# Linear attention, queries' pass: another order of projection and output product, two tiles to an operation

## The chip, the cores and the metric

The kernel runs on one core of one Trainium2 chip. The metric is the device time of one execution in microseconds (us), as the median of several runs. Engines: PE is TensorE (matrix products and transposes), PEld its weight loads, DVE is VectorE, ACT is ScalarE, POOL is GpSimd, SP issues DMAs.

## The reference, cut to what matters

The whole program is a graph network of two layers over 6250 nodes with 256 channels: layer norms, a graph convolution, a hyperbolic mixer, two mixtures of experts and an edge attention. The change touches one part of the second layer, the linear attention. In the reference, cut:

```
qkv = (x @ Wqkv.T + bqkv)  ->  q, k, v of 8 heads with 32 channels
v1 = concat([1, v]);  vN = v1 / N
qn = normalise(q * scale) * (scale * temperature);  kn = normalise(k) * scale
kv_mod = einsum('hni,hnj,hne->hije', kn, kn, vN)
kv     = einsum('hnd,hne->hde', kn, vN);  vsum = sum(vN)
y = A * einsum('hni,hnj,hije->hne', qn, qn, kv_mod) + scale**2 * einsum('hnd,hde->hne', qn, kv) + scale**4 * vsum
y_norm, y = y[..., :1], y[..., 1:]
out = (y / y_norm) @ Wproj.T + bproj
```

`y_norm` is the denominator, the rest of `y` the numerator. `out` is added to the rows that the layer works on.

## The kernel before

The program works through its phases one after the other, each in a block that begins and ends with a barrier over all engines. The linear attention (`linear_phases`) has two passes over the 49 tiles of 128 rows. The first sums over keys and values into `Sn` (numerators) and `Sd` (denominators). The second, the queries' pass, is the one that changes. It takes two tiles, a pair, at a time: 24 pairs and one last single tile. A loop holds two pairs; the first and last pairs stand outside of it.

Each engine has its own list of work, and they wait for each other by counting semaphores (`projected`, `rowed`, `squared`, `norms`, `roots`, `ready`, `turned`, `evacuated`, `met`, `divided`, `out_done`, `added`). `after(turn, n)` is the pair n later. An engine works its list strictly as written here; nothing reorders it. For one pair, with heads in two halves (`hf`, four heads each) and two tiles (`t`):

- ACT `copy` (L1755) brings the columns of X of the pair into `xs`; PE `project` (L1812) multiplies them with the weights into `pqp`, one tile after the other through the same half bank; DVE `take` (L1887) adds the bias and writes `row`.
- ACT `square` (L1761), DVE `measure` (L1895, the sum over a head), ACT `root` (L1766), then DVE three small operations (L1922 to L1924) and `normalised` (L1525 to L1528), which writes the normalised row twice side by side (`twice`) and the linear and squared terms (`extra`, whose last column holds ones).
- DVE `features` (L1520, `pair_features`) multiplies channels by shifted channels, four heads at a time, into `feat`: four such operations for a pair.
- PE `turn_over` (L1826, L1829) transposes one set (one half of one tile: four heads by way of the two banks of `pt`, then the extra terms by way of `px`); ACT `evacuate` (L1775, L1777) copies each into `fT` and `xT`.
- PE `meet` (L1840, L1843) multiplies with `Sn` and `Sd` for one half of both tiles: 80 records that write four groups of 32 rows; numerators go to `pN`, denominators to `pD`, turn by turn.
- DVE `divide` (L1905 reciprocal, L1906 product) writes `oT`. PE `finish` (L1852) multiplies `oT` with the output weights into the other half of `pqp`, one tile after the other; DVE `finish` (L1913, L1914) adds the bias and adds the result to `kept_X`.

The order of work in one turn before: PE turns over the first half, projects the next pair, meets the first half, turns over and meets the second half, and finishes the pair. DVE does, tile by tile, the normalisation and the first half's features of the pair, then `divide` of the second half of the pair before and its `finish`, then the second half's features, `take` and `measure` of the next pair, and `divide` of the first half. ACT evacuates the two sets of the first half, then copies, squares and takes roots for the next pair, then evacuates the second half.

Of the kernel before, what the change touches and what calls it, by code (L numbers as in the profile page):

```python
# [27 lines left out]
P = 128  # L28
N = 6250
D = 256  # L30
# [1460 lines left out]
def linear_phases(nc, k, a, dst):  # L1491
# [6 lines left out]
    with ExitStack() as es:  # L1498
# [11 lines left out]
        twice = s.sb("twice", [P, 2, H1, 2 * D1])  # L1510
        extra = s.sb("extra", [P, 2, H1, XW])
# [3 lines left out]
        def pair_features(out, b, h0, h1):  # L1515

            t = twice[:, b]
# [4 lines left out]
        def normalised(chain, b, x, factor):  # L1522

            f3 = x.rearrange("p (h c) -> p h c", c=D1)
            chain(nc.vector.tensor_tensor(twice[:, b, :, 0:D1], f3, factor.unsqueeze(2).to_broadcast((P, H1, D1)), ALU.mult))  # L1525
            chain(nc.vector.tensor_copy(twice[:, b, :, D1:], twice[:, b, :, 0:D1]))
            nc.vector.tensor_copy(extra[:, b, :, 0:D1], twice[:, b, :, 0:D1])
            chain(nc.vector.tensor_tensor(extra[:, b, :, D1:2 * D1], twice[:, b, :, 0:D1], twice[:, b, :, D1 // 2:D1 // 2 + D1], ALU.mult))  # L1528

        es2 = ExitStack()  # L1530
        with es2:
            s2 = Scope(nc, es2, "kv")
            row = s2.sb("row", [P, 2, 2 * D])
# [10 lines left out]
            with nc.Block() as block:  # L1544
# [86 lines left out]
                def _(dve):  # L1631
# [7 lines left out]

                    def take(turn):  # L1640
# [9 lines left out]
                    def tile(turn, t, more=True):  # L1650
# [11 lines left out]
                        normalised(chain, b, row[:, b, 0:D], nrm[:, b, 1, :])  # L1662
                        pair_features(feat[:, b, 0:4].rearrange("p h (d c) -> p h d c", c=D1), b, 0, 4).then_inc(featured.sem, 1)
                        if more:
                            take(after(turn, 1))
                        pair_features(feat[:, b, 4:8].rearrange("p h (d c) -> p h d c", c=D1), b, 4, 8).then_inc(featured.sem, 1)
# [55 lines left out]
        with es2:  # L1722
            s2 = Scope(nc, es2, "q")
            row = s2.sb("row", [P, 2, D])
            feat = s2.sb("feat", [P, 2, 4, (PD - 1) * D1])
# [12 lines left out]
            copied, projected, rowed, squared, norms, roots, ready, out_done, added = (Count(s2.sem(n), c) for n, c in (  # L1738
                ("copied", 1), ("projected", 2), ("rowed", 2), ("squared", 2), ("norms", 2), ("roots", 2), ("ready", 4), ("out_done", 2), ("added", 2)))
            turned, evacuated = Count(s2.sem("turned"), 20), Count(s2.sem("evacuated"), 20)  # L1740
            met, divided = Count(s2.sem("met"), 2), Count(s2.sem("divided"), 2)

            def sets(tiles):

                return [(hf, t) for hf in range(2) for t in range(tiles)]

            with nc.Block() as block:
                @block.scalar
                def _(act):
# [3 lines left out]
                    def copy(turn, t, n):  # L1753
                        projected.wait(act, after(turn, -1), 2)
                        nc.scalar.activation(xs[:, :, 0:n * P], k.XT[:, :, bass.ds(t * P, n * P) if turn[0] is not None else slice(t * P, (t + n) * P)],  # L1755
                                             ACT.Copy).then_inc(copied.sem, 1)

                    def square(turn, n):
                        for t in range(n):
                            rowed.wait(act, turn, t + 1)  # L1760
                            nc.scalar.activation(sq[:, t], row[:, t], ACT.Square).then_inc(squared.sem, 1)  # L1761

                    def root(turn, n):
                        for t in range(n):
                            norms.wait(act, turn, t + 1)
                            nc.scalar.activation(nrm[:, t, 1, :], nrm[:, t, 0, :], ACT.Sqrt).then_inc(roots.sem, 1)  # L1766

                    def evacuate(turn, hf, t):
                        for h in range(5):
                            n = (hf * 2 + t) * 5 + h + 1  # L1770
                            turned.wait(act, turn, n)
# [8 lines left out]
                    def batch(turn, tile, n=2, more=2):  # L1780
                        for j, (hf, t) in enumerate(sets(n)):
                            evacuate(turn, hf, t)
                            if n < 2 and j == 0:
                                evacuated.wait(act, turn, 5)
                                act.sem_inc(evacuated.sem, 5)
                            if j == n - 1 and more:
                                copy(after(turn, 1), tile + 2, more)
                                square(after(turn, 1), more)
                                root(after(turn, 1), more)

                    copy((None, 0), 0, 2)
                    square((None, 0), 2)
                    root((None, 0), 2)
                    with act.Fori(0, PAIRS // 2 - 1) as i:
                        batch((i, 0), i * 4)
                        batch((i, 1), i * 4 + 2)
                    batch((None, PAIRS - 2), NT - 5)
                    batch((None, PAIRS - 1), NT - 3, more=1)
                    batch((None, PAIRS), NT - 1, 1, 0)

                @block.tensor
                def _(pe):
                    for x in (projected, turned, met, out_done):
                        x.open(pe)

                    def project(turn, n):
# [7 lines left out]
                        if n < 2:  # L1814
                            projected.wait(pe, turn, 1)
                            pe.sem_inc(projected.sem, 1)

                    def turn_over(turn, hf, t):
                        ready.wait(pe, turn, hf * 2 + t + 1)
                        j = t  # L1820
                        for h in range(5):
                            n = (hf * 2 + t) * 5 + h + 1
                            evacuated.wait(pe, turn, n - 5 if h == 4 else (n - 2 if h >= 2 else n - 3))
                            if h < 4:
                                for c in range(NCH):
                                    last = nc.tensor.transpose(pt[:, h % 2, c * P:(c + 1) * P], feat[:, j, h, c * P:(c + 1) * P], k.ident[:])  # L1826
                            else:
                                for x in range(4):
                                    last = nc.tensor.transpose(px[0:XW, x * P:(x + 1) * P], extra[:, t, 4 * hf + x], k.ident[:])  # L1829
                            last.then_inc(turned.sem, 1)  # L1830

                    def meet(turn, hf, n):
                        evacuated.wait(pe, turn, (hf * 2 + n - 1) * 5 + 5)
# [13 lines left out]
                    def finish(turn, n):  # L1847
                        divided.wait(pe, turn, 2)
                        for t in range(n):
# [5 lines left out]
                    def batch(turn, n=2, more=2):  # L1855
                        for t in range(n):
                            turn_over(turn, 0, t)
                        if n < 2:
                            turned.wait(pe, turn, 5)
                            pe.sem_inc(turned.sem, 5)  # L1860
# [3 lines left out]
                        for t in range(n):  # L1864
# [4 lines left out]
                    project((None, 0), 2)  # L1869
                    with pe.Fori(0, PAIRS // 2 - 1) as i:  # L1870
                        batch((i, 0))
# [1403 lines left out]
```

## Time and profile before

| what | value |
|---|---|
| median of 3 runs | 10447.95 us (10446.92 to 10461.34) |
| the profiled execution | 10451.04 us |
| its span | 10449.4 us |
| mean granted clock of TensorE over the span | 0.894 of full speed |
| queries' pass, window 4532.00 to 5456.00 | 924.00 us: PE busy 667.87, DVE 500.53, ACT 299.53, granted clock 0.84 |

The span is what the trace covers, from the first to the last instruction; the execution's own time lies a little above it. Busy times of different engines overlap, so they don't add up to the span.

### The profile page before, as it was taken

The numbers are of one execution on the slowest core, as the hardware profiler recorded it, in microseconds if no ns is written. First come the engines' busy times: TensorE is split into PE (matmuls) and PEld (weight loads), VectorE is DVE, ScalarE is ACT, GpSimd is POOL, SyncE is SP. The second block draws the span as 40 slices with busy tenths as digits, with TensorE's granted clock in tenths as the row PEclk, the third lists the DMA queues.
The fourth block names the chain that finished last, engine by engine and source line by source line (L and its number), as shares of the span: only waits on it lengthen the run. The fifth ranks groups of instructions, "written<-read, shape, count | busy, mean of one in ns | idle before, by whom it ended". The sixth has DMA issues, their size and how long they took to land. (4 is left out here: it accounts for less than half of the span.)

```text
span 10449.4 us, 160998 instructions
## 1 busy us (share of the span) xinstructions
PE 8038.1 (77%) x46004; PEld 5689.3 (54%) x46004; DVE 6584.3 (63%) x11147; ACT 2436.5 (23%) x5103; POOL 3394.1 (32%) x2984
## 2 busy tenths in 40 slices
PE   3388569999999795767765788888888888686594
PEld 3144368888888663234443455555555555454362
DVE  5346657777779635965553688888888888523004
ACT  3034311111110021123321233333333333122120
POOL 0400035555556300000000465656565656200103
PEclk7699779999999898988887899999999999788697
DMA  1100011111111210000002555555555555300222
GB/s 52 29 3 0 0 34 29 26 29 26 29 27 26 41 35 31 0 0 0 0 8 113 149 163 160 164 160 164 160 164 160 164 160 163 89 9 30 91 70 68
DMA packets 517731, 738.35 MB, mean 71 GB/s; under 512 B 169973, under 2 KB 373735, under 8 KB 515739
## 3 DMA queue, kind: packets, MB, share of 16 engines
q0 software_dynamic: 177728, 476.09, 16.8%
q1 hardware_dynamic: 339931, 261.38, 8.4%
q8 instruction: 35, 0.57, 0.0%
q14 instruction: 37, 0.30, 0.0%
HBM read 656.63 MB, written 81.66 MB: 71 GB/s over the span
## 5 line engine op out<-in xcount | busy, mean ns | idle before, releaser
L2313 POOL DMA_INDIRECT kept_XT<-ktable,edge_coli x1248 | 1465.1, 1174 | 972.4 <-PE edge_pacc L2437 609.5
L1203 PE MATMUL gate_sums<-gate_pick,gate_wide 128*120 128x350 bf16 x9216 | 1406.3, 312 | 118.9 <-DVE gate_wide L1139 118.9
L1027 POOL DMA_INDIRECT gate_gs<-gate_stable,gate_idx x1024 | 1162.2, 1135 | 960.5 <-DVE gate_idx L1091 669.8
L1203 PEld LDWEIGHTS gate_sums<-gate_pick,gate_wide 128*120 128x120 bf16 x9216 | 1214.9, 133 | 287.5 <-issue 134.2
L2404 PE MATMUL edge_pq<-kept_X,edge_MT 128*128 x3312 | 936.1, 417 | 41.1 <-issue 33.0
L2437 PE MATMUL edge_pacc<-kept_XT,edge_M 128*128 128x264 f32 x2448 | 959.5, 481 | 0.0
L2514 ACT ACTIVATE sums_acc<-edge_pacc x1632 | 638.4, 391 | 1282.4 <-PE edge_pacc L2437 1248.1
L2404 PEld LDWEIGHTS edge_pq<-kept_X,edge_MT 128*128 128x128 f32 x3312 | 555.5, 197 | 396.7 <-issue 357.1
L2436 PE MATMUL edge_pacc<-edge_zb 128*128 128x264 bf16 x1632 | 494.6, 303 | 309.2 <-DVE edge_pacc L2627 293.2
L2436 PEld LDWEIGHTS edge_pacc<-edge_zb 128*128 128x128 bf16 x1632 | 164.0, 101 | 742.1 <-issue 736.1
L2313 POOL DMA_INDIRECT edge_rest<-ktable,edge_coli x416 | 452.5, 1088 | 304.6 <-PE edge_pacc L2437 189.6
L2577 DVE TENSOR_TENSOR kept_XT<-kept_XT,edge_pq 128x512 f32<-128x512 f32 x622 | 412.6, 684 | 203.1 <-PE edge_pq L2404 196.8
L2570 DVE TENSOR_TENSOR kept_XT<-kept_XT,edge_pep 128x1024 f32<-128x1024 f32 x312 | 381.0, 1221 | 185.1 <-PE edge_pep L2384 165.7
L322 PE MATMUL ln_pt<-kept_ident,ln_rows 128*128 128x128 f32 x686 | 158.4, 423 | 426.3 <-DVE ln_rows L253 369.4
L2437 PEld LDWEIGHTS edge_pacc<-kept_XT,edge_M 128*128 128x128 f32 x2448 | 435.8, 222 | 61.0 <-issue 23.4
L2082 POOL IOTA ord_grid<- 128x48 int32 x1 | 0.2, 173 | 1377.5 <-POOLq L146 1377.5
L2486 ACT ACTIVATE edge_MT<-edge_pmt 128x512 f32<-128x512 f32 x414 | 247.3, 597 | 810.0 <-PE edge_pmt L2391 807.9
L1122 DVE TENSOR_SCALAR gate_pick<-gate_iota_lo,gate_lo 128x1050 bf16<-128x1050 f16 x1024 | 425.2, 490 | 0.9
L1139 DVE TENSOR_TENSOR gate_wide<-gate_hot,gate_m 128x960 bf16<-128x960 f32 x384 | 421.7, 1153 | 4.4
L2584 DVE TENSOR_REDUCE edge_S<-kept_XT 128x32 f32<-128x1024 f32 x311 | 379.4, 1220 | 16.2
L322 PEld LDWEIGHTS ln_pt<-kept_ident,ln_rows 128*128 128x128 f32 x686 | 139.5, 226 | 444.8 <-issue 444.8
L3028 DVE TENSOR_TENSOR kept_XT<-ex_py,ex_b 128x2048 f32<-128x2048 f32 x8 | 18.3, 2292 | 548.5 <-PE ex_py L2992 548.5
(560 smaller groups left out, 14736.5 us busy)
## 6 DMA issues: line engine op xcount, KB each, us to landing
edge_attr<-in_edge_attr SPq DMA_DIRECT2D x1664, 32.0 KB
gate_row<-gate_rows SPq DMA_DIRECT2D x130, 256.0 KB
edge_mask<-step_mask SPq DMA_DIRECT2D x824, 28.2 KB
kept_XT<-ktable,edge_coli POOLq DMA_INDIRECT x1248, 3.6
gate_gs<-gate_stable,gate_idx POOLq DMA_INDIRECT x1024
kept_XT<-in_L_ffn_w SPq DMA_DIRECT2D x16, 1024.0 KB, 9.3
early_experts<-gate_y SPq DMA_DIRECT2D x49, 256.0 KB, 2.2
moe_ey<-early_experts SPq DMA_DIRECT2D x14, 896.0 KB, 6.1
```

The costliest lines, as they stand in the source:

```text
L1027: nc.gpsimd.indirect_dma_start(gs[:, g[1] % 2, u, :], None, stable, bass.IndirectOffsetOnAxis(ap=idx[:, g[1] % 2, u:u + 1], axis=0)).then_ ...
L1122: last = nc.vector.tensor_scalar(pick[:, g[1] % 2, u, :], iota_lo[:], steps(lo, g, 1, u), None, ALU.is_equal)
L1139: last = nc.vector.tensor_tensor(wide[:, b, r].rearrange("p u (h c) -> p u h c", c=MW), hot[:].unsqueeze(3).to_broadcast((P, U0, RH, MW)), ...
L1203: last = nc.tensor.matmul(sums[0:RW, c, 0:RB], wide[:, g[1] % 2, r, u, :], pick[:, g[1] % 2, u, c * RB:(c + 1) * RB], start=False, stop=False)
L2313: nc.gpsimd.indirect_dma_start(kv(g, h)[:, n % HG, H1:], None, ktable, bass.IndirectOffsetOnAxis(ap=coli[:, g[1] % 2, n:n + 1], axis=0)).t ...
L2404: last = nc.tensor.matmul(pq[:, m, j % 2 * D:(j % 2 + 1) * D], MT[:, q % 2, j, :], qf[:, bass.ds(r[0], D)], start=True, stop=True)
L2436: nc.tensor.matmul(pacc[:, bass.ds(r[1], VP)], zb[:, 0:P], zb[:], start=True, stop=False, skip_group_check=True)
L2437: nc.tensor.matmul(pacc[:, bass.ds(r[0], VP)], M[:, g[1] % 2, n, :], kv(g, h)[:, j, 0:VP], start=False, stop=False, skip_group_check=True) ...
L2514: nc.scalar.activation(accf[:, bass.ds(r[3], VP)], pacc[:, bass.ds(r[2], VP)], ACT.Copy).then_inc(flushed.sem, 1)
L2570: nc.vector.tensor_tensor(k4, k4, ep.unsqueeze(2).to_broadcast((P, 4, H1, D1)), ALU.add).then_inc(biased.sem, 1)
L2577: nc.vector.tensor_tensor(k2, k2, pq[:, m].rearrange("p (j c) -> p j c", c=D), ALU.mult).then_inc(q_used.sem, 1)
L2584: chain(nc.vector.tensor_reduce(S[:, b, :, 4 * q:4 * q + 4].rearrange("p h j -> p j h"), key_rows(g, q).rearrange("p j (h c) -> p j h c", ...
```

## The change

Six things change in the queries' pass. (1) PE projects the next pair at the start of a turn, before the first half's transposes; ACT copies two pairs ahead. (2) PE's output product of a pair moves into the next turn, between that turn's first transposes and first `meet`. (3) DVE's order is new: `divide` of the second half of the pair before, then `take`, `measure` and `normalised` of the next pair, the second half's features, `finish` of the pair before, `divide` of the first half, the first half's features of the next pair. (4) ACT squares and takes roots for the next pair between the first and the second set. (5) `take`, the square, `measure`, the root, the small operations, `normalised` and DVE's `finish` work on both tiles in one operation; `finish` adds the product to X first and then the bias, so `res` goes. (6) The PSUM banks are dealt out anew: `pq` two banks for the projection, `pout` one bank for both tiles' output, `pND` one bank for each half with numerators and denominators side by side; `meet` works off all numerators before the denominators. `twice` and `extra` are doubled for pairs that alternate, and GpSimd sets the ones of the new `extra` once, which PE and DVE wait for (`made`). The first pass only gets its own copies of `twice`, `extra` and `normalised`.

```diff
-            res = s2.sb("res", [P, 2, D])
-            pqp = s2.ps("pqp", [P, 512])
+            nq = s2.sb("nq", [P, 2, 2, H1])
+            twice = s2.sb("twice", [P, 2, 2, H1, 2 * D1])
+            extra = s2.sb("extra", [P, 2, 2, H1, XW])
+            pq = s2.ps("pq", [P, 2, 512])
+            pout = s2.ps("pout", [P, 2, D])
             pt = s2.ps("pt", [P, 2, 512])
             px = s2.ps("px", [P, 512])
-            pN = s2.ps("pN", [P, 2, 512])
-            pD = s2.ps("pD", [P, 2, 512])
+            pND = s2.ps("pND", [P, 2, 2, 2 * P])
...
+                @block.gpsimd
+                def _(pool):
+                    nc.gpsimd.memset(extra[:], 1.0).then_inc(made, 1)
...
+                    def copy(turn):
+                        projected.wait(act, after(turn, -1), 1)
+                        nc.scalar.activation(xs[:, :, 0:tiles(turn) * P], k.XT[:, :, span(turn, P)], ACT.Copy).then_inc(copied.sem, 1)
+
+                    def norm(turn):
+                        n = tiles(turn)
+                        rowed.wait(act, turn, 1)
+                        nc.scalar.activation(sq[:, 0:n], row[:, 0:n], ACT.Square).then_inc(squared.sem, 1)
+                        norms.wait(act, turn, 1)
+                        nc.scalar.activation(nq[:, 1, 0:n, :], nq[:, 0, 0:n, :], ACT.Sqrt).then_inc(roots.sem, 1)
...
+                    def batch(turn):
+                        evacuate(turn, 0, 0)
+                        if later(turn, 1):
+                            norm(after(turn, 1))
+                        if tiles(turn) == 2:
+                            evacuate(turn, 0, 1)
+                        if later(turn, 2):
+                            copy(after(turn, 2))
+                        for t in range(tiles(turn)):
+                            evacuate(turn, 1, t)
...
                 @block.tensor
...
+                    def project(turn):
                         copied.wait(pe, turn, 1)
-                        added.wait(pe, after(turn, -2), 2)
-                        for t in range(n):
-                            rowed.wait(pe, turn, t)
+                        rowed.wait(pe, after(turn, -1), 1)
+                        for t in range(tiles(turn)):
                             for c in range(KD):
-                                last = nc.tensor.matmul(pqp[:, 0:D], xs[:, c, t * P:(t + 1) * P], w[:, c, 0:D], start=c == 0, stop=c == KD - 1)
-                            last.then_inc(projected.sem, 1)
+                                last = nc.tensor.matmul(pq[:, t, 0:D], xs[:, c, t * P:(t + 1) * P], w[:, c, 0:D], start=c == 0, stop=c == KD - 1)
+                        last.then_inc(projected.sem, 1)
...
-                        for c in range(NCH + 1):
-                            for out, S in ((pN, Sn), (pD, Sd)):
+                        for out, S in ((0, Sn), (1, Sd)):
+                            for c in range(NCH + 1):
                                 for h in range(4):
-                                    o = out[32 * h:32 * h + 32, hf, 0:n * P]
+                                    o = pND[32 * h:32 * h + 32, hf, out, 0:n * P]
...
+                    def finish(turn):
                         divided.wait(pe, turn, 2)
-                        for t in range(n):
-                            added.wait(pe, turn, t)
+                        added.wait(pe, after(turn, -1), 1)
+                        for t in range(tiles(turn)):
                             for hf in range(2):
-                                last = nc.tensor.matmul(pqp[:, D:2 * D], oT[:, hf, t * P:(t + 1) * P], wp[:, hf, :], start=hf == 0, stop=hf == 1)
-                            last.then_inc(out_done.sem, 1)
+                                last = nc.tensor.matmul(pout[:, t], oT[:, hf, t * P:(t + 1) * P], wp[:, hf, :], start=hf == 0, stop=hf == 1)
+                        last.then_inc(out_done.sem, 1)
+
+                    def batch(turn):
+                        if later(turn, 1):
+                            project(after(turn, 1))
+                        for t in range(tiles(turn)):
                             turn_over(turn, 0, t)
-                        if more:
-                            project(after(turn, 1), more)
-                        meet(turn, 0, n)
-                        for t in range(n):
+                        if turn[0] is not None or turn[1] > 0:
+                            finish(after(turn, -1))
+                        meet(turn, 0)
+                        for t in range(tiles(turn)):
                             turn_over(turn, 1, t)
-                        meet(turn, 1, n)
-                        finish(turn, n)
+                        meet(turn, 1)
...
                 @block.vector
...
+                    def take(turn):
+                        n = tiles(turn)
+                        projected.wait(dve, turn, 1)
+                        nc.vector.tensor_tensor(row[:, 0:n], pq[:, 0:n, 0:D], bias[:, 0:D].unsqueeze(1).to_broadcast((P, n, D)), ALU.add).then_inc(rowed.sem, 1)
...
+                    def finish(turn):
+                        n = tiles(turn)
+                        out_done.wait(dve, turn, 1)
+                        x = dst[:, span(turn), :]
+                        nc.vector.tensor_tensor(x, x, pout[:, 0:n], ALU.add).then_inc(added.sem, 1)
+                        added.wait(dve, turn, 1)
+                        chain(nc.vector.tensor_tensor(x, x, bp[:].unsqueeze(1).to_broadcast((P, n, D)), ALU.add))
+
+                    def batch(turn):
+                        first = turn[0] is None and turn[1] == 0
                         chain.fresh()
+                        if not first:
+                            divide(after(turn, -1), 1)
+                        if later(turn, 1):
+                            take(after(turn, 1))
+                            measure(after(turn, 1))
+                            normalised(after(turn, 1))
+                        features(turn, 1)
+                        if not first:
+                            finish(after(turn, -1))
+                        divide(turn, 0)
+                        if later(turn, 1):
+                            features(after(turn, 1), 0)
```

## Rows read from the trace of the kernel before

**Rows 1.** The page, its first line.

```profile
span 10449.4 us, 160998 instructions
```

**Rows 2.** Waits of 4570 to 5410: in total, times, longest.

```profile
PE q_pqp L1852 <- DVE q_oT L1906: 132.5, 23, 5.8
...
PE q_pqp L1852 <- DVE kept_X L1914: 24.9, 23, 1.1
```

**Rows 3.** Windows: stretch, length, busy time (instructions) by engine, granted clock, DMA.

```profile
4576.90:5434.50 857.60, 622.83 (x5885) 426.34 (x5885) 464.71 (x680) 280.26 (x573) 0.00 (x0) 0.85 0.00 0
...
4949.80:4987.10 37.30, 26.45 (x256) 18.34 (x256) 20.92 (x32) 12.18 (x25) 0.00 (x0) 0.87 0.00 0
4987.10:5024.40 37.30, 28.37 (x256) 19.17 (x256) 18.91 (x30) 12.26 (x25) 0.00 (x0) 0.82 0.00 0
```

**Rows 4.** Timeline, 4960 to 5000: start, length, engine, operation, [idle before].

```profile
4966.70 1.13 PE L1812 MATMUL q_pqp<-lin_w,lin_xs 128*128 128x256 f32 x4 [0.52 <-DVE q_row L1887]
...
4967.76 0.64 PE L1840 MATMUL q_pN<-q_fT,lin_Sn 128*32 128x256 f32 x8
...
4968.33 0.42 ACT L1761 ACTIVATE lin_sq<-q_row 128x256 f32<-128x256 f32 x1 [1.23 <-DVE q_row L1887]
...
4968.78 0.42 DVE L1895 TENSOR_REDUCE lin_nrm<-lin_sq 128x8 f32<-128x256 f32 x1 [0.16 <-ACT lin_sq L1761]
...
4969.23 0.21 ACT L1766 ACTIVATE lin_nrm<-lin_nrm 128x8 f32<-128x8 f32 x1 [0.37 <-DVE lin_nrm L1895]
...
4972.22 1.09 PE L1826 MATMUL q_pt<-kept_ident,q_feat 128*128 128x128 f32 x8
...
4974.98 1.07 PE L1826 MATMUL q_pt<-kept_ident,q_feat 128*128 128x128 f32 x8
...
4975.72 1.07 ACT L1775 ACTIVATE q_fT<-q_pt 128x512 f32<-128x512 f32 x2
...
4977.34 0.60 PE L1829 MATMUL q_px<-kept_ident,lin_extra 128*65 128x128 f32 x4
...
4978.06 0.17 DVE L1922 TENSOR_SCALAR lin_nrm<-lin_nrm 128x8 f32<-128x8 f32 x1 [3.49 <-PE q_px L1829]
...
4978.67 0.64 PE L1840 MATMUL q_pN<-q_fT,lin_Sn 128*32 128x256 f32 x8 [0.73 <-ACT q_xT L1777]
...
4980.24 2.29 DVE L1520 TENSOR_TENSOR q_feat<-lin_twice 128x2048 f32<-128x2048 f32 x1
...
4989.01 2.07 PE L1852 MATMUL q_pqp<-lin_wp,q_oT 128*128 128x256 f32 x4 [5.82 <-DVE q_oT L1906]
...
4994.05 3.55 PE L1826 MATMUL q_pt<-kept_ident,q_feat 128*128 128x128 f32 x16
```

**Rows 5.** Timeline: the output product's start one pass before and one after.

```profile
4952.21 2.07 PE L1852 MATMUL q_pqp<-lin_wp,q_oT 128*128 128x256 f32 x4 [5.73 <-DVE q_oT L1906]
...
5027.81 2.07 PE L1852 MATMUL q_pqp<-lin_wp,q_oT 128*128 128x256 f32 x4 [5.72 <-DVE q_oT L1906]
```

**Rows 6.** Windows inside one pass, columns as in rows 3.

```profile
4989.00:4995.90 6.90, 5.79 (x17) 4.10 (x17) 1.70 (x4) 0.60 (x1) 0.00 (x0) 0.50 0.00 0
...
5000.90:5002.20 1.30, 0.00 (x0) 0.00 (x0) 1.30 (x1) 1.13 (x3) 0.00 (x0) 1.00 0.00 0
...
5003.90:5007.50 3.60, 3.60 (x24) 1.87 (x28) 1.17 (x3) 1.13 (x4) 0.00 (x0) 0.53 0.00 0
```

**Rows 7.** Groups of instructions by shape, 4570 to 5410: busy, mean ns.

```profile
L1520 DVE TENSOR_TENSOR q_feat<-lin_twice 128x2048 f32<-128x2048 f32 x90 | 206.3, 2292 | 71.0 <-PE q_px L1829 67.6
...
L1905 DVE RECIPROCAL q_rD<-q_pD 128x256 f32<-128x256 f32 x45 | 78.9, 1753 | 76.5 <-PE q_pD L1843 76.5
...
L1755 ACT ACTIVATE lin_xs<-kept_XT 128x512 f32 x21 | 13.1, 624 | 0.0
```

**Rows 8.** The first pass's `row`: duration in ns, least, median, most.

```profile
L1643 DVE TENSOR_TENSOR kv_row<-kv_pk,lin_bias x49: 680/683/692, 4093.4 to 4504.4; 128x512 f32<-128x512 f32 x49
```

**Rows 9.** The same view of `extra`.

```profile
L1556 POOL MEMSET lin_extra<- x1: 967/967/967, 4078.7 to 4078.7; 128x1040 f32 x1
```

More of the change, by code:

```diff
@@ L1532, in linear_phases @@
             s2 = Scope(nc, es2, "kv")
+            twice = s2.sb("twice", [P, 2, H1, 2 * D1])
+            extra = s2.sb("extra", [P, 2, H1, XW])
             row = s2.sb("row", [P, 2, 2 * D])
@@ new lines, in linear_phases, with tiles, tile_at, span @@
+            ready, turned, evacuated = Count(s2.sem("ready"), 4), Count(s2.sem("turned"), 20), Count(s2.sem("evacuated"), 20)
+            met, divided = Count(s2.sem("met"), 2), Count(s2.sem("divided"), 2)
+            LAST = (None, PAIRS)
+            def tiles(turn):
+                return 1 if turn[0] is None and turn[1] == PAIRS else 2
+            def tile_at(turn):
+                return turn[1] * 2 if turn[0] is None else turn[0] * 4 + turn[1] * 2
+            def span(turn, size=1):
+                t, n = tile_at(turn), tiles(turn)
+                return slice(t * size, (t + n) * size) if turn[0] is None else bass.ds(t * size, n * size)
@@ L1751, in _ @@
                         x.open(act)
[L1753 to L1758, printed above, removed]
-                        for t in range(n):
-                            rowed.wait(act, turn, t + 1)
-                            nc.scalar.activation(sq[:, t], row[:, t], ACT.Square).then_inc(squared.sem, 1)
-                    def root(turn, n):
-                        for t in range(n):
-                            norms.wait(act, turn, t + 1)
-                            nc.scalar.activation(nrm[:, t, 1, :], nrm[:, t, 0, :], ACT.Sqrt).then_inc(roots.sem, 1)
+                    def copy(turn):
[7 more added lines that the diff above has]
+                        nc.scalar.activation(nq[:, 1, 0:n, :], nq[:, 0, 0:n, :], ACT.Sqrt).then_inc(roots.sem, 1)
                     def evacuate(turn, hf, t):
                         for h in range(5):
-                            n = (hf * 2 + t) * 5 + h + 1
-                            turned.wait(act, turn, n)
+                            turned.wait(act, turn, (hf * tiles(turn) + t) * 5 + h + 1)
                             if t == 0:
@@ L1778, in evacuate @@
                             ins.then_inc(evacuated.sem, 1)
[L1780 to L1799, printed above, removed]
+                    def batch(turn):
[8 more added lines that the diff above has]
+                            evacuate(turn, 1, t)
+                    copy((None, 0))
+                    norm((None, 0))
+                    copy((None, 1))
+                    batches(act, batch)
                 @block.tensor
@@ L1877, in _ @@
+                    project((None, 0))
+                    batches(pe, batch)
+                    finish(LAST)
                 @block.vector
@@ new lines, in features, with divide @@
+                    def features(turn, hf):
+                        for t in range(tiles(turn)):
+                            if hf:
+                                turned.wait(dve, turn, t * 5 + 5)
+                            else:
+                                turned.wait(dve, after(turn, -1), (2 + t) * 5 + 5)
+                            pair_features(feat[:, t].rearrange("p h (d c) -> p h d c", c=D1), twice[:, turn[1] % 2, t], 4 * hf, 4 * hf + 4).then_inc(ready.sem, 1)
+                    def divide(turn, hf):
+                        n = tiles(turn) * P
@@ L1907, in divide @@
                         divided.hold(dve, turn, hf + 1)
-                    def finish(turn, tile, n):
-                        for t in range(n):
-                            out_done.wait(dve, turn, t + 1)
-                            x = dst[:, tile + t, :] if isinstance(tile, int) else tile_of(dst, tile + t)
-                            chain(nc.vector.tensor_tensor(res[:, t], pqp[:, D:2 * D], bp[:], ALU.add))
-                            nc.vector.tensor_tensor(x, x, res[:, t], ALU.add).then_inc(added.sem, 1)
@@ L1952, in _ @@
+                    take((None, 0))
+                    measure((None, 0))
+                    normalised((None, 0))
+                    features((None, 0), 0)
+                    batches(dve, batch)
+                    divide(LAST, 1)
+                    finish(LAST)
                     chain.fresh()
```

150 lines of the change are left out of this document (53 added, 97 removed).

## The prediction, on record before the result

> **What bounds the kernel now.** The page comes first: one core, a span of 10449.4 us [rows 1], the phases one after another, each between barriers. Only the queries' pass of the linear attention is changed, so everything else is taken to stay, and the question is how long that pass is. The windows say: from the start of its first output product at 4576.90 to that of its last full pair it is 857.6 us, which is 23 periods of 37.29 us [rows 3]. In it PE is busy for 622.83 us, DVE for 464.71 and ACT for 280.26; no engine is full, so it is order and waits that set the length. That view also gives PE's granted clock, 0.85 of full speed in the mean.
>
> Next the waits. The largest wait of PE itself is for DVE's oT: 132.5 us in 23 passes, 5.8 us each, and then 24.9 us for `kept_X`, the sum that must leave the single output bank before the second tile's product may enter it [rows 2]. (ACT waits far more, but for PE; nobody is short of ACT.) The timeline of one pass shows why. After the second `meet` PE has nothing: DVE is at the next pair's normalisation and both its features before it comes to the reciprocal, so the output product starts at 4989.01 after 5.82 us of idleness; its second tile waits again, 1.1 us in the mean of [rows 2]; the next transposes start at 4994.05 [rows 4]. The two products take 5.04 us from first start to that point, where at full clock four records take 1.06 (4966.70 to 4967.76, the second tile of the projection). They are slow because the clock has fallen: 0.50 for 4989.00 to 4995.90 [rows 6], the lower level, 1.2 GHz, after 5.8 us in which PE did nothing.
>
> **The change, part by part, as a schedule of one pass.** Time 0 is where PE leaves the second `meet` of pair t-1. All prices are at full clock, by starts to next starts.
>
> - *Projection of pair t+1, first on PE, both tiles into two banks.* Its inputs were copied a pair earlier and the row of pair t was taken long ago, so neither of its old waits is left (0.52 us before the second tile in the row shown). Two tiles are 2 x 1.06 = 2.1 us [rows 4]: 0 to 2.1.
> - *Transposes of the first half.* One set runs 4972.22 to 4974.98, 2.8 us; two sets to the point where PE could go on, 4972.22 to 4977.34 + 0.60, are 5.7 us [rows 4]. Alone they would end at 7.8.
> - *New wait: `norm(t+1)` stands on ACT between the first and the second set.* ACT would begin the second set's evacuation 3.5 us after the first set's start (4975.72). Now it first squares two tiles, waits for DVE's reduction, and takes the root; behind it stand the five evacuations, and PE waits for them because `pt` has two banks. Today's chain for one tile runs 4968.33 to 4968.78 to 4969.23 plus 0.21, 1.11 us with both hand-overs [rows 4]. For two tiles the square grows from 0.42 to at most 0.62 (ACT's 128x512 copy, [rows 7]), and the reduction from 0.42 to about 0.68 (DVE's 128x256 against 128x512 addition, 0.42 and 0.683, [rows 4, 8]); its bounds are 0.42 and twice that, 0.84. That makes 1.57 us. DVE itself is not late: its reciprocal and product of pair t-1 (1.75 [rows 7] and some 0.42) and the taking of the row (0.68) are over at 3.2, and the square ends at 6.2. I take 1.57; the second set ends at 9.4. The Trainium skill, "PSUM — Partial Sum Buffer", section "Engine vs sequencer instructions", says that the queues of ScalarE and VectorE are strictly first in, first out; by that the whole chain stands before the evacuations, while an engine that could pass a waiting root would lose only the square's 0.62 and the pass would be 0.95 us shorter. No run here shows ACT passing a wait.
> - *Output product of pair t-1, after those sets.* DVE divided at 2.4, seven us earlier, so the 5.8 us wait goes; both tiles fit in one bank side by side, so the 1.1 us goes; at full clock 2.1 us instead of 5.04. The last evacuation of the second set lies beside it, so the 0.73 us that PE waits at 4978.67 [rows 4] goes from this half. It ends at 11.5.
> - *`meet`, all numerators and then all denominators, one bank for a half.* As many records; 4967.76 to 4972.22 is 4.46 us [rows 4]. Two records of a matmul already add into the same place one behind the other, so I charge nothing for the order. Ends at 16.0.
> - *Second half.* 4972.22 to 4978.67 is 6.45, and 4.46 again: 22.4 and 26.9.
> - *DVE's new order.* It has the root at 7.1. The normalisation of a tile, from its first operation at 4978.06 to the features at 4980.24, is 2.18 us [rows 4]; for two tiles in one operation it lies between 2.18 and 4.36, by the 0.42 to 0.683 ratio 3.5. Then two features of 2.29 each [rows 7]: ready at about 12.9 and 15.2, while PE asks for them at 16.0 and 18.7. Even at 4.36 they are in time. The additions of pair t-1 (some 1.5), the division of the first half (2.2, asked for only a pass later) and the features of pair t+1 follow, the last after the fourth set's transposes at some 21.6, done by 24; PE asks at 29. DVE's sum falls from the 20.92 of a clean pass [rows 3] by what at least eight merged pairs save, 2 x 0.42 - 0.68 = 0.16 each, to at most 19.6 of 26.9. So nothing of DVE's is on the path any more, and what is late next is ACT, in the place named.
> - *Once only:* GpSimd sets the ones in `extra` for four tiles; as many for two took 0.97 us [rows 9], so about 2 us before the first projection. The last pass gains some us back by the same output product. I put both ends together at nothing, ten us, one pass's gain, either way.
>
> **The clock.** 26.9 supposes full clock. Today there is, beside the fall after 5.8 us, a second one: in nine of 23 passes the window reads 0.82 instead of 0.86 or 0.87 (one of each in [rows 3]), and in the pass of the timeline it is 0.53 for 5003.90 to 5007.50, after 1.3 us of an idle PE and a projection broken by a wait [rows 6]. Such a pass takes 5027.81 - 4989.01 = 38.80 us, the one before it 4989.01 - 4952.21 = 36.80 [rows 4, 5]: the price is 2.0 us. The new schedule leaves an idle PE of about 1.6 + 0.3 us in the second set, of that very kind. I charge the same share, 2.0 x 9/23 = 0.8 us; the bounds are 0 and 2.0. The Trainium skill, "TensorE: Matmul & The Clock Gate", section "HAM oscillation — how this bites in real kernels", holds that a loop that waits in every pass can fall back in every pass; by that it is 2.0 and a pass of 28.9. For the 5.8 us wait the trace agrees (0.50 behind it); for the short one only in nine passes of 23.
>
> **Sum.** 26.9 + 0.8 = 27.7 us a pass, against 37.29: 9.6 x 23 = 221 us. The profiled execution took 10451.04 us, its span and 1.6 us around it; minus 221 that is 10230. The median of the runs is 3.1 us lower, so I predict 10227 us, 2.1% faster.
>
> **The rivals.**
> A. *The clock falls in every pass* behind ACT's new wait. For it: the nine passes. Against it: the fourteen. 28.9 us a pass, 8.4 x 23 = 193 us: 10255.
> B. *Full clock, or a shorter stop on ACT.* For it: the half pass from 4972.22 on kept its speed with the short stops that its sets have today. 26.9 us gives 239 us: 10209; with a reduction and a square that cost no more than one tile's, 0.5 us less, 10197.
> C. *Adding into one place stalls `meet`.* Numerators no longer alternate with denominators, and if each of the twenty groups in a pass waited out the group before, its modelled 0.64 [rows 4] against the 0.45 between starts (4.46 for ten groups), that is 0.2 x 20 = 4 us a pass: 31.7, 129 us gained, 10319. Against it are the pairs of records and the projection's own sums, which show no such gap.
> D. *The wait only moves.* DVE's features for the third set come later than PE asks: that needs the chain from ACT's square to them to be longer by 3.0 us than priced, and for no gain at all by 13.5; then it is 10448. Nothing in the rows is that long.
> E. *Slower: PE stays at the lower clock all through,* since no stretch is left without short stops. Then projection, product and both `meet`s double, 2.1 + 2.1 + 8.9 = 13.1 us more, and the four sets, which ACT paces, lengthen by something between nothing and their own 2.8 each; by half of that the pass is 45.6, 8.3 x 23 = 191 us more than today, 10639 (bounds 10511 and 10767). It decides for slower from 10.4 of these 18.7 us on, a mean clock under about 0.72. Against it: the mean is 0.85 today with far longer stops, and it was back at 1.00 by 5000.90 [rows 6], some eleven us after the long one.
>
> **How the numbers follow.** Forecast (27 to 28.2 us a pass) 0.47; A and what lies up to 30 us 0.24; B 0.17; C 0.05; D, with gains under 100 us, 0.04; E 0.03. The range takes in A with another us a pass of waits not seen here (10255 + 23) and B with ten us of ends: 10187 to 10280. A difference of 0.2%, 21 us, is about what a measurement of this kernel can tell from no change: faster 0.95, same 0.02, slower 0.03.
>
> **What would show it.** In the changed profile: a pass of 27 to 28 us in the queries' stage; no wait of PE for oT or `kept_X`; one new wait of PE for an evacuation in the second set, 1.5 to 2 us, with ACT's root waiting for DVE before it; a mean clock in the stage of 0.93 or more; DVE waiting for `meet` and for transposes. Wrong would be: `meet` longer than 4.5 us at full clock (C); PE waiting for features (D); a clock near 0.85 (A or E).

## The result and the profile after

The changed kernel takes 10177.3 us, the median of 4 runs (10170.40 to 10180.69), against 10450.03 us before: a ratio of 0.9736, 95% interval 0.9724 to 0.9749. That is 2.6% less where 2.1% was forecast, and 10 us below the lower end of the range. The profiled execution took 10180.69 us, 49 less than the 10230 that the sum gave for it. Its first line on the page, which answers to [rows 1]:

```profile
span 10179.0 us, 160491 instructions
```

The span is 270.4 us shorter. The windows of the changed kernel (stretch, length, busy time and instructions of PE, PEld, DVE, ACT and POOL, granted clock, DMA) show that nearly all of it comes from the queries' pass: from the first to the last two-tile output product it is 592.71 us where it was 857.60 [rows 3], 264.9 less.

```profile
4579.05:5171.76 592.71, 516.72 (x5860) 373.54 (x5859) 426.98 (x430) 263.46 (x522) 0.00 (x0) 1.00 0.00 0
4657.20:4683.20 26.00, 22.59 (x257) 16.34 (x256) 18.87 (x20) 11.53 (x24) 0.00 (x0) 1.00 0.00 0
4683.20:4709.20 26.00, 22.58 (x257) 16.32 (x256) 18.70 (x19) 11.53 (x24) 0.00 (x0) 1.00 0.00 0
```

The granted clock reads 1.00, the upper level (2.4 GHz), where it was 0.85, and it does so in every pass. PE's busy time fell by 106 us with nearly as many records (5860 for 5885): none of them runs at the lower level any more.

The waits from 4570 to 5150 (who waited for whom: us in total, times, longest) answer to [rows 2]. PE waits neither for oT nor for `kept_X`; what is left is its wait for evacuations.

```profile
DVE q_rD L1928 <- PE q_pND L1856: 70.0, 23, 3.1
DVE q_nq L1900 <- ACT lin_sq L1786: 61.1, 23, 2.7
PE q_pt L1838 <- ACT q_fT L1796: 59.1, 89, 1.8
...
ACT q_nq L1788 <- DVE q_nq L1900: 17.1, 23, 0.8
PE q_pND L1853 <- ACT q_xT L1798: 16.1, 22, 0.7
```

One pass in the timeline, as in [rows 4] (start, length, engine, operation, in brackets the idle time before it and what ended it):

```profile
4909.54 1.99 PE L1828 MATMUL q_pq<-lin_w,lin_xs 128*128 128x256 f32 x8
...
4911.37 1.04 PE L1838 MATMUL q_pt<-kept_ident,q_feat 128*128 128x128 f32 x8
...
4914.16 1.07 PE L1838 MATMUL q_pt<-kept_ident,q_feat 128*128 128x128 f32 x8
...
4914.90 0.62 ACT L1786 ACTIVATE lin_sq<-q_row 128x512 f32<-128x512 f32 x1
4915.56 0.69 DVE L1900 TENSOR_REDUCE q_nq<-lin_sq 128x16 f32<-128x512 f32 x1 [2.64 <-ACT lin_sq L1786]
4916.27 0.22 ACT L1788 ACTIVATE q_nq<-q_nq 128x16 f32<-128x16 f32 x1 [0.75 <-DVE q_nq L1900]
4916.40 1.07 ACT L1796 ACTIVATE q_fT<-q_pt 128x512 f32<-128x512 f32 x2
...
4917.03 1.15 PE L1838 MATMUL q_pt<-kept_ident,q_feat 128*128 128x128 f32 x8 [1.79 <-ACT q_fT L1796]
...
4918.45 1.89 PE L1865 MATMUL q_pout<-lin_wp,q_oT 128*128 128x256 f32 x8
...
4919.67 4.49 DVE L1517 TENSOR_TENSOR q_feat<-q_twice 128x2048 f32<-128x2048 f32 x2
4920.27 1.93 PE L1853 MATMUL q_pND<-q_fT,lin_Sn 128*32 128x256 f32 x32
...
4924.73 1.09 PE L1838 MATMUL q_pt<-kept_ident,q_feat 128*128 128x128 f32 x8
...
4931.18 1.07 PE L1853 MATMUL q_pND<-q_fT,lin_Sn 128*32 128x256 f32 x16 [0.73 <-ACT q_xT L1798]
```

PE goes from work to work with one long stop, 1.79 us in the second set (the next longest is the 0.73 us before the second `meet`), and behind it the transposes take 1.15 us, as they do behind stops of 0.3 us. The chain that makes it stands above it: square 4914.90, reduction 4915.56, root 4916.27, first evacuation 4916.40. It is 1.50 us from square to evacuation, and PE waits only for its end. The next pass's projection starts at 4935.64 by the same view, 26.10 us after this one's.

### The profile page after: what moved, and what is told of

It is laid out like the page before. It is cut to its first block and busy times, and to the rows that moved or that the text cites. A ratio compares the mean times of both kernels' runs of the same rounds, so it can differ in the third digit from the quotient of the medians.

```text
span 10179.0 us, 160491 instructions
## 1 busy us (share of the span) xinstructions
PE 7918.5 (78%) x46004; PEld 5622.9 (55%) x46004; DVE 6548.1 (64%) x10883; ACT 2422.1 (24%) x5055; POOL 3379.7 (33%) x2985
## 5 line engine op out<-in xcount | busy, mean ns | idle before, releaser
L2643 DVE TENSOR_TENSOR kept_XT<-kept_XT 128x2048 f32<-128x2048 f32 x153 | 351.6, 2298 | 0.0
```

## The experiments

One theory was tested against a rival in each run. The theory: the pass is a chain on PE, its length is what PE does at the full clock plus its stops, and a stop also costs clock once it is long enough. The rivals say that the part in question is free, or that something else is dear. Each ratio is against the kernel before in runs on the same chip; that kernel's own medians lie between 10443.9 and 10450.03 us, so a difference in us between two runs is good to some 6 us.

**The output product back in its own turn.** All other parts stay.

```diff
-                        if turn[0] is not None or turn[1] > 0:
-                            finish(after(turn, -1))
                         meet(turn, 0)
...
                         meet(turn, 1)
+                        finish(turn)
```

> The changed kernel with PE's output product back in its own turn, right after the second meet; all else stays. My theory: PE waits there for the reciprocal and product of DVE, now first in DVE's order, 2.4 us, and waits 0.73 us again for the last evacuation before the first meet: 3.1 us a pass, 23 x 3.1 = 71 us more, about 10248 us, at a granted clock still at or near 1.00. The rival (the later place of the product is what gave the gain): most of the 5.8 us and of the slow clock come back, 8 us a pass or more, 10360 us or above.

Measured: 10282.1 us, ratio 0.9847 (0.9832 to 0.9862). PE waits for oT again, though less than half of what [rows 2] shows, as DVE now divides first. The timeline of PE has the price:

```profile
4905.96 3.49 PE L1865 MATMUL q_pout<-lin_wp,q_oT 128*128 128x256 f32 x8 [2.44 <-DVE q_oT L1927]
...
4916.67 1.15 PE L1838 MATMUL q_pt<-kept_ident,q_feat 128*128 128x128 f32 x8 [1.79 <-ACT q_fT L1796]
...
4936.99 1.99 PE L1865 MATMUL q_pout<-lin_wp,q_oT 128*128 128x256 f32 x8 [2.41 <-DVE q_oT L1927]
```

Behind the stop of 2.4 us the product takes 3.1 to 3.7 us in 18 of the 24 passes, and 1.99 in the other six; behind the stop of 1.79 us in the same passes the transposes are never slower than 1.15. `meet` now waits some 0.8 us for the last evacuation in both halves, where the product had covered one. So of the 105 us that the product's delay is worth, some 24 x (2.4 + 0.8) = 77 are waits and about 28 are clock: the 18 slowed products alone are 26 us longer than at 1.99. The expectation had the waits and not the clock.

**The projection back ahead of the first `meet`.** The norm moves behind the second set with it, since its data come later.

```diff
-                        if later(turn, 1):
-                            project(after(turn, 1))
                         for t in range(tiles(turn)):
                             turn_over(turn, 0, t)
                         if turn[0] is not None or turn[1] > 0:
                             finish(after(turn, -1))
+                        if later(turn, 1):
+                            project(after(turn, 1))
                         meet(turn, 0)
```

> The changed kernel with one part undone: the next pair's projection again behind the first half's transposes and the output product, ahead of the first meeting, with the norm behind the second set. Theory (projection first gives VectorE the time that it needs for the next pair's rows and so for the features): the third set's features come late, TensorE stops about 3.2 us there, and the granted clock may fall after it: 10219, up to 10260 with the clock below 1.00. Rival (the place of the projection is free, the gain is all from the product's delay): 10177 or below.

Measured: 10264.51 us, 0.9820 (0.9805 to 0.9835). The features are late and PE stops for them in every pass, a little longer than expected; the granted clock is 0.92 from 4600 to 5100. Waits from 4570 to 5150, and one such stop in PE's timeline:

```profile
DVE q_row L1895 <- PE q_pq L1828: 137.7, 20, 6.9
...
PE q_pt L1838 <- DVE q_feat L1517: 65.3, 19, 3.5
PE q_pt L1838 <- ACT q_fT L1796: 17.7, 59, 0.3
...
4652.68 3.49 PE L1838 MATMUL q_pt<-kept_ident,q_feat 128*128 128x128 f32 x16 [3.41 <-DVE q_feat L1517]
```

Behind each of the stops of 3.2 us and more the sixteen transposes take 3.2 to 3.8 us, where they take 2.49 in the changed kernel (4924.73 to 4926.07 + 1.15). So with DVE's order as it is, the place of the projection is not free: DVE stands idle for up to 6.9 us before the row, with the second half's features behind it in its list. An order in which these features come ahead of the row, with the projection late, was not run.

**DVE's division first, and nothing else,** put into the kernel before (`divide` and `finish` of the pair before ahead of the normalisation).

```diff
+                        if before:
+                            divide(after(turn, -1), 1, before)
+                            finish(after(turn, -1), tile - 2, before)
...
-                        if before:
-                            divide(after(turn, -1), 1, before)
-                            finish(after(turn, -1), tile - 2, before)
```

> The kernel before with one part of the change alone: DVE does the division of the second half and the two additions of the pair before ahead of the normalisation and features. My theory: the wait moves. PE gets oT after 2.4 us instead of 5.8, but then stands until normalisation and features of the first tile are done, some 11.0 us after the second meet as against 10.9 before, and waits 1.7 us more for the second tile's features: 0 to 2 us a pass longer, 10450 to 10495 us. The rival (DVE's order is what gave the gain): 3.4 us a pass shorter, about 10370 us, or less with a better clock.

Measured: 10529.95 us, 1.0076 (1.0061 to 1.0091), slower than before and by more than expected. The wait for oT shrinks from 5.8 to 2.4 us and comes back as one for features, 5.6 us; the clock is 0.80. Waits from 4570 to 5410:

```profile
PE q_pt L1826 <- DVE q_feat L1520: 117.6, 24, 5.6
PE q_pqp L1852 <- DVE q_oT L1906: 50.0, 21, 2.4
```

So DVE's division first does not shorten the pass on its own: DVE still has the normalisation, the features and the division to do in one gap of PE. In the changed kernel it does the next pair's features a turn ahead, which takes the row early and `twice` and `extra` doubled; no run undoes the doubling alone.

**One tile to an operation** in all that the change joined except DVE's `finish`.

```diff
-                        nc.scalar.activation(sq[:, 0:n], row[:, 0:n], ACT.Square).then_inc(squared.sem, 1)
+                        for t in range(n):
+                            last = nc.scalar.activation(sq[:, t], row[:, t], ACT.Square)
+                        last.then_inc(squared.sem, 1)
...
```

(The root, `take`, `measure`, the small operations and `normalised` alike.)

> The changed kernel with one tile to an operation again in the taking, square, reduction, root, small operations and normalisation; the order stays. My theory: only the part between the two sets counts; two squares, two reductions and two roots make the stop on ACT about 0.6 to 0.7 us longer, 24 x 0.65 = 16 us, about 10193 us, and DVE's other 1.8 us a pass cost nothing. The rival (fewer DVE operations gave a good part of the gain): 2.4 us a pass more, 58 us, about 10235 us.

Measured: 10214.22 us, 0.9773 (0.9759 to 0.9786), 37 us above the changed kernel and between the theory's 10193 and the rival's 10235. PE's stop grew by a quarter of a microsecond only, 1.79 to 2.03, which is 6 us over 24 pairs. The rest is clock: 0.96 in the mean of 4600 to 5100, and two-tile products of 2.28 to 3.36 us behind the stop in 14 of 24 pairs, 1.89 in the others.

**The same on DVE alone.** `take`, the small operations and `normalised` one tile at a time; square, reduction and root with two, so that the stop stays.

> The changed kernel with VectorE's bias addition, small operations and normalised copies one tile to an operation, while ScalarE's square and root and VectorE's reduction keep two tiles, so that TensorE's stop stays what it was. Theory (two tiles to an operation matter only through the stop): 10177, within 5, clock 1.00, stop 1.8 us. Rival (VectorE's longer operations are what cost 37 us when all of it went tile by tile): 10205 to 10214, with a TensorE wait for the third set's features.

Measured: 10170.6 us, 0.9744 (0.9731 to 0.9757): no difference from the changed kernel, the stop 1.8, clock 1.00. DVE is busy for 378.88 us of 500 instead of 359.69 and nobody waits for it. The joined operations are worth something only in the chain between square and root.

**The stop itself,** made longer by 1, 4 and 18 small squares on ACT (128x32, into a scratch tile, idle work) ahead of the norm's square.

```diff
                         rowed.wait(act, turn, 1)
+                        for j in range(18):
+                            nc.scalar.activation(idle[:, j], row[:, 0, 0:D1], ACT.Square)
```

> The changed kernel with one small idle ScalarE square (128x32) ahead of the norm's square in each pass; it does nothing for the result. Estimate: TensorE's one stop in a pass grows from 1.79 to about 1.9 us. Theory (the granted clock begins to fall somewhere between a stop of 1.79 us, where it held, and one of 2.03 us, where it fell in some passes): the stop alone costs 0.1 x 24 = 2.5 us, and the clock either holds (10180) or falls in a few passes (up to 10195). Rival (the clock has nothing to do with it, and tile-by-tile work was dear on VectorE): 10180, clock 1.00.

> The same with four small idle squares: the stop grows to about 2.2 to 2.3 us (estimate from small ScalarE squares of 0.1 to 0.12 us each). Theory: the stop costs 0.45 x 24 = 11 us, and the granted clock falls in most passes for part of the pass, which adds 1.0 to 2.0 us to each of 23: 10211 to 10234, mean clock 0.93 to 0.97 in the stage. Rival (only the length of the stop counts): 10188, clock 1.00.

> The same with eighteen small idle squares: the stop grows to about 3.8 to 4.0 us. Theory: the stop costs 2.1 x 24 = 50 us and the granted clock falls in every pass, 1.5 to 2.5 us in each of 23: 10262 to 10285, mean clock 0.90 to 0.95 in the stage. Rival (only the length of the stop counts): 10228, clock 1.00.

| idle squares | PE's stop, us | median, us | ratio to before (95%) | clock, 4600 to 5100 | two-tile products slowed |
|---|---|---|---|---|---|
| 0 (changed kernel) | 1.79 | 10177.3 | 0.9736 (0.9724 to 0.9749) | 1.00 | 0 of 24 |
| 1 | 1.91 | 10201.13 | 0.9766 (0.9751 to 0.9781) | 0.96 | 13 of 24 |
| 4 | 2.25 to 2.33 | 10200.33 | 0.9768 (0.9753 to 0.9783) | 0.97 | 11 of 24 |
| 18 | 3.93 | 10283.74 | 0.9849 (0.9834 to 0.9864) | 0.89 | 23 of 24 |

The last of the 24 products stands in the turn of the single tile, which has no such stop. One small square, which makes the stop 0.12 us longer, costs 24 us (24.0 in the trace too, from the first to the last two-tile product), of which the stop itself is 0.12 x 24 = 3. Two passes of the run with one square, in PE's timeline; after the same stop the transposes begin at full speed and the product is slow in the first, and the transposes are slow already in the second:

```profile
4678.96 1.15 PE L1841 MATMUL q_pt<-kept_ident,q_feat 128*128 128x128 f32 x8 [1.91 <-ACT q_fT L1799]
4679.94 0.92 PE L1844 MATMUL q_px<-kept_ident,q_extra 128*65 128x128 f32 x4
4680.65 3.30 PE L1868 MATMUL q_pout<-lin_wp,q_oT 128*128 128x256 f32 x8
...
4706.86 1.60 PE L1841 MATMUL q_pt<-kept_ident,q_feat 128*128 128x128 f32 x8 [1.91 <-ACT q_fT L1799]
4708.25 1.06 PE L1844 MATMUL q_px<-kept_ident,q_extra 128*65 128x128 f32 x4
```

The third pass is clean, and then the pattern repeats: from the fifth pair on, two passes of three fall at a stop of 1.91 us; at 2.3 us it is mostly every second one, at 3.93 all. That is why four squares cost no more than one: they lengthen every pass by another 0.4 us and spare some of them the fall. The rival, that only the stop's length counts, is refuted at all three lengths (10180, 10188 and 10228 against what the table has). My own numbers hit at 18 squares and missed at the other two, 6 us too low and 11 too high, since I had taken the share of passes that fall to rise steadily; the 6 us are no more than the spread named above.

**The norm out of the way.** ACT copies and does the norm after the second set's evacuations, beside the first `meet`; DVE measures after its first two features and normalises after `finish`.

```diff
                         evacuate(turn, 0, 0)
-                        if later(turn, 1):
-                            norm(after(turn, 1))
                         if tiles(turn) == 2:
                             evacuate(turn, 0, 1)
                         if later(turn, 2):
                             copy(after(turn, 2))
+                        if later(turn, 1):
+                            norm(after(turn, 1))
```

> The changed kernel (10177 us) with ACT's square and root put behind the second set's evacuations, and DVE's second-half features put ahead of its reduction, so that nothing of DVE stands between PE's first and second set. My theory (PE's own work plus the stop on ACT sets the pass; DVE is off the path): the stop of 1.79 us falls to the usual 0.31, a pass goes from 26.05 to about 24.6 us, 24 x 1.48 = 35 us less, some 10142 us. The rival (DVE's chain is as long as the pass, and the stop only fills time in which PE would wait for features): PE waits for features of the third set instead, no change, 10177 us.

Measured: 10134.99 us, 0.9699 (0.9686 to 0.9712), 42 us below the changed kernel. The stop is 0.31 us like the others, and the pass 24.60 us from projection to projection at a clock of 1.00.

**The projection under the last evacuation,** on top of that: two pairs ahead, between the second half's transposes and the second `meet`, where PE still waits 0.73 us; DVE takes the row of the pair first thing in its turn.

```diff
                             turn_over(turn, 1, t)
+                        if later(turn, 2):
+                            project(after(turn, 2))
                         meet(turn, 1)
```

> The changed kernel with the norm's ScalarE and VectorE steps moved behind the second set (as in the run that came to 10135) and, besides, each pair's projection two passes ahead and put between the second half's transposes and the second meeting, where TensorE waited 0.7 us for the last eviction; VectorE takes the projection first. Theory: the pass falls from 26.05 to about 23.9 us (1.45 from the stop, 0.7 from the wait at the meeting), 2.15 x 24 = 52: 10125, and about 10 to 15 below the run with the norm late alone. Rival (the projection's evictions or the transposes now wait elsewhere, so the wait only moves): 10135, as with the norm late alone, or more.

Measured: 10122.76 us, 0.9684 (0.9671 to 0.9697), the fastest of all. By starts of the product its pass is 23.76 us, with 475.11 of 500 us of PE busy:

```profile
4903.84 1.89 PE L1865 MATMUL q_pout<-lin_wp,q_oT 128*128 128x256 f32 x8
...
4915.68 1.89 PE L1828 MATMUL q_pq<-lin_w,lin_xs 128*128 128x256 f32 x8
...
4917.50 1.94 PE L1853 MATMUL q_pND<-q_fT,lin_Sn 128*32 128x256 f32 x32
```

The 0.73 us before the second `meet` is gone: its row (the last) has no bracket, since PE goes on from the projection without idling. Against the version before it the pass is 0.84 us shorter, 20 us in all; the medians differ by 12, and the two intervals overlap, so that this last step is shown by the pass and not by the times.

## Why the prediction was right, and where it was wrong

**Right: what the change does.** The 5.8 and 1.1 us waits went, the wait that came is on ACT in the second set (1.79 us, forecast 1.5 to 2), and DVE's features for the third set are done in time: their second ends at 4919.67 + 4.49 = 4924.16, PE asks for the first at 4924.73. The two undone moves show that the late product is needed, and, with DVE's order as it is, the early projection.

**The step that failed: the clock.** I charged 0.8 us a pass, from the nine of 23 passes before in which the clock fell a second time, "of that very kind". It never fell: 1.00 in all passes. In this pass 1.79 us lies just below where falls begin: 1.91 us already brings them. So the share read from the passes before did not carry over to the new stop: they had two stops close together, 1.3 us of an idle PE and then a projection broken by a wait of 0.52 us [rows 4, 6], the changed ones have one. That two short stops count as one long one was not tested. The rule cited there, of a loop that waits in every pass ("TensorE: Matmul & The Clock Gate" in the Trainium skill, "HAM oscillation — how this bites in real kernels"), agrees with the run with 3.93 us, where each pass fell. The loop that the Trainium skill describes there waits 3 to 5 us, so it does not say what 1.79 us does; here no pass fell behind it. The charge was 0.8 x 23 = 18 us of the miss. Rival B, full clock, was the case that came; its times, 10209 and 10197, were still 32 and 20 us too high.

**Terms of the schedule that were mis-sized.** By starts to next starts in the timeline above:

| step | forecast, us | measured, us |
|---|---|---|
| projection of two tiles | 2.1 | 1.83 |
| two sets with ACT's stop | 5.7 + 1.57 | 7.08 |
| output product of two tiles | 2.1 | 1.82 |
| `meet`, first half | 4.46 | 4.46 |
| second half's sets | 6.45 | 6.45 |
| `meet`, second half | 4.46 | 4.46 |

The sum is 26.10 where I had 26.9 (rounded up from 26.84): 0.8 x 23 = 18 us. Most of it, 0.55 us, is the price of four PE records: 1.06 us, from a row that began behind a wait and ended in other work, where eight in a row take 1.83. The stop's chain, built from bounds, was right within 0.1 us: square to evacuation 1.50 for 1.57, reduction 0.69 for 0.68.

**The ends.** I put them at nothing. The last two-tile product now stands in the short turn of the single tile, so the last two intervals between products are 24.67 and 19.96 us instead of 26.10, 7.6 us. Outside the 23 passes the span lost another 270.4 - 264.9 = 5.5: from the last two-tile product's start to the last addition the pass now takes 13.7 us where it took 21.0, and the rest of the program took some 2 us more. The wait for GpSimd's 1.84 us (some 2 forecast) is in that. Together 13 us, just beyond the ten that I allowed. 18 + 18 + 13 is the 49 us of the miss, all three on the same side, which is why the time fell below a range that held each of them.

**The other rivals.** A (a fall in every pass) came with the stop of 3.93 us, and in the run with the projection back, behind its stops of 3.2 to 3.5 us; how short a stop suffices for it, between 2.4 us (18 passes of 24) and that, was not tried. C (adding into one place) is refuted: 4.46 us with all numerators first. D did not come with the change, but it is what the order alone does in the kernel before. E did not come: the lowest mean clock, from 4600 to 5100 of any run, is 0.80, with the order alone. The PSUM banks were not tried one by one.

That ACT does not pass its waiting root, which I took from the order of its queue ("PSUM — Partial Sum Buffer" in the Trainium skill, "Engine vs sequencer instructions"), is what the rows show: evacuations that PE had made ready stand behind the root at 4916.27, and the run with the norm put later in ACT's list got the time back.

## What to carry to other kernels

When an engine's stops are removed, price the pass that is left at full clock by the shortest clean stretch of each operation. Keep the clock's charge apart, as one case without a fall and one with a fall in every pass: a share read from passes with other stops (two close together, as here) does not carry over, and a run with a few idle operations more or less shows on which side a stop lies. A chain between two engines (square, reduction, root) that stands in an in-order list ahead of evacuations is paid by whoever waits for these; behind them, beside a `meet` of 4.46 us, it cost nothing. Moving one engine's order alone can make things worse: the product's wait, the division and the features hung together, and in these runs they went only with the projection moved as well.

## What the runs showed of the hardware that was not expected

The edge of the clock's fall is sharp in this pass. One stop of 1.79 us a pass left the clock at 1.00 in all 24 pairs, one of 1.91 us cost 13 of 24 pairs part of their speed, and the 0.12 us between them cost 24 us, eight times its own length. Above the edge the share of passes that fall depends on the stop in no simple way (13, 14, 11 of 24 at 1.91, 2.03 and 2.3 us, every one at 3.2 us and more) and follows regular patterns; at 1.91 us the slow stretch begins a little earlier in the pass from each group of three to the next. What sets the pattern stays open. The runs with idle squares lengthen the pass together with the stop and do not tell the two apart; for the stop speaks the run with the product back, where in passes of 31 us a stop of 2.4 us brought falls and one of 1.79 us none.
